# A two-layer graph attention kernel: the first x tile's product in one piece, an earlier head mask, and new orders for TensorE's and SyncE's lists

## The chip, the cores and the metric

The kernel runs on all 8 cores of one Trainium2 chip. Each core computes two of the sixteen graphs and talks to no other core. The metric is the device time of the slowest core, in microseconds (us). TensorE is called PE below, VectorE DVE, ScalarE ACT, GpSimd POOL and SyncE SP, as the profile does.

## The reference

Per graph: x is 1024 nodes by 512 features, adj a 1024 x 1024 mask of 0 and 1; there are 8 heads of 64 features.

```python
# layer 0
Wh_l = leaky_relu((x @ W_l).reshape(B, H, N, d), 0.2)
Wh_r = leaky_relu((x @ W_r).reshape(B, H, N, d), 0.2)
e    = Wh_l @ a + swapaxes(Wh_r @ a, 2, 3)
att  = softmax(where(adj[:, None] > 0, e, -9e15), axis=-1)
x    = layernorm(x + elu((att @ Wh_r).reshape(B, N, H * d)))
# layer 1
h    = einsum('bnf,hfo->bhno', x, W)
s1, s2 = einsum('bhno,ho->bhn', h, a1), einsum('bhno,ho->bhn', h, a2)
e    = leaky_relu(s1[..., :, None] + s2[..., None, :], 0.2)
attn = softmax(where(adj[:, None] > 0, e, -9e15), axis=-1)
x    = layernorm(x + transpose(attn @ h).reshape(B, N, H * d))
```

The term Wh_l @ a is the same along a row of the softmax and cancels, so W_l is not used by the kernel.

## The kernel before

Every engine runs a list written out by hand (the dictionary `ORDER`): an entry such as `project0*4` runs the next four pieces of the stage `project0`. Nothing is reordered at run time. An engine does its list from front to back and waits at semaphores, and the DMAs of one engine are issued in the order of its list.

A core has two graphs, b = 0 and b = 1, each in 8 tiles of 128 nodes. Tiles are counted through both graphs, 0 to 15.

**First layer.** SP loads W_r in four pieces (`load_w0`) and x transposed, tile by tile (`load_xt`). ACT rounds each tile to a high part `xT_hi` (`split_x`, L678), DVE makes the low part `xT_lo` (L877), and PE multiplies: per tile and per chunk k of four, three matmuls of 128 x 512 (`hi x hi`, `hi x lo`, `lo x hi`), 12 per tile. Tiles 0 and 1 are done together in `first0` (L1124 to L1144), while the weights still arrive: chunk 0 of both tiles with a few filler transposes between (`keep_busy`, L1120), then the other chunks in the order written in L1136. When chunk 3 of a tile is done the semaphore `projected` rises. Tiles 2 to 15 are `project0` (L1146): tile n waits for `xT_lo` of its tile and for the eviction of tile n-4 (`y_out`). ACT's `split_x` of tile n waits for `projected` of tile n-2, because `xT_hi` and `xT_lo` have two buffers. ACT's `leaky` (L687) evicts the product to `wh`; for a tile of the second graph it first waits until POOL has read that part of `wh` for the first graph (`xw0_ready`, POOL's `weigh0`, L569).

POOL's `weigh0` needs exp of the shifted scores. These need the greatest score per head: DVE `top0` reduces it, PE turns it (`turn_top0`, L1187), DVE makes a diagonal of it (L912), PE spreads it over the partitions (`spread_top0`, L1191), DVE subtracts (L922), and ACT takes the exponential (L710).

Between the tiles PE also prepares the second layer's weights: `turn_w1` and `turn_a` are transposes, and `weigh_w1` (L1172, four pieces k of 4 small matmuls, 8 instructions in the trace, into `ps_ax`) multiplies W by a1 and a2. Only after all four do ACT and DVE finish W (`low_w1`, semaphore `w1_ready`). SP's first `load_rows` and PE's first `sum0` wait for `w1_ready`.

`sum0` (L1193) is the masked sum over neighbours, 32 pieces of 16 matmuls. After it come ELU and layer norm per tile: ACT and DVE make the ELU, POOL adds the row tile of x (L582), DVE takes statistics, POOL the reciprocal root, ACT scales (`norm0`, L735).

**SP between the layers.** The four row buffers are in `x_res`. `load_rows` (L480) loads a tile of x once the store of the tile four before it has landed; `store_x1` (L489) stores the normalised tile to a scratch in HBM once ACT has made it; `load_x1` (L494) reads the scratch back with another assignment of nodes to partitions: it begins when all 8 stores of its graph have landed. `load_residual` (L503) loads the second layer's residual of graph 1 into slots that `split_x1` has freed: its piece 0 waits until PE has transposed tile 12 (`x_turned` 13).

**Second layer.** PE transposes a loaded tile (`split_x1`, L1215), ACT and DVE split it, `project1` multiplies by W (24 matmuls, L1229 to L1237). `turn_top1`/`spread_top1` spread the greatest score as above, `rows1` (L1248) turns the scores to rows, `spread` (L1261) spreads one head's scores with the matrix `pick`, DVE makes gates from it (L1037), `all1` (L1278) and `sums1` (L1302) are the masked sums.

**The head mask.** `pick` is a 0/1 matrix of 8 x 128 columns. POOL writes it in `pick_raw` with a memset and two selects (L547, L550), ACT copies it to `pick` (L696, `pick_ready`). `pick_raw` lies in `x_res[:, T + 2:T + 4]`, where two chunks of the raw W_r lie first, so POOL waits until DVE has read all of W_r (`w0_ready`), and SP's first `load_rows` waits for `pick_ready`, because the rows come into the same place.

Of the kernel before, what the change touches and what calls it, by code (L numbers as in the profile page):

```python
# [14 lines left out]
P = 128  # L15
# [71 lines left out]
        "load_w0 load_xt*2 load_w0*3 load_xt*4 load_w1 load_xt*10 load_rows*4 store_x1*4 load_rows*4 store_x1*4 "  # L87
        "load_rows*4 load_x1*8 store_x1*4 load_rows*4 store_x1*4 load_x1*8 load_residual*4 store1*2 load_residual*2 "
        "store1*2 load_residual*2 store1*12 "),
# [81 lines left out]
def program(nc, xT, x, adjT, W_r, a, W, a1, a2, out, x1_d):  # L171
    B, N, D = x.shape
    H, _, d = W.shape
    T = N // P
    TH = T // 2
    NH = N // 2
    KC = D // P
# [12 lines left out]
    with ExitStack() as ctx:  # L190
# [5 lines left out]
        x_res = sb("x_res", [P, T + TH, D], F32)  # L196
# [67 lines left out]
        pick_raw = x_res[:, T + 2:T + 4, :].rearrange("p a (h m) -> p (a h) m", m=P)  # L264
# [7 lines left out]
        xw_flat = xw[:, :, :, :].rearrange("p t a c -> p (t a c)")  # L272
        xw0 = [xw_flat[:, i * T * C:(i + 1) * T * C].rearrange("p (t c) -> p t c", t=T) for i in range(2)]
# [22 lines left out]
        w0_ready = sem("w0_ready")  # L296
# [163 lines left out]
        def _(sp):  # L460
# [19 lines left out]
            def load_rows(b, k):  # L480
                m = b * T + k
                if m == 0:
                    sp.wait_ge(w1_ready, 2)
                    sp.wait_ge(pick_ready, 1)
# [42 lines left out]
        def _(pool):  # L527
# [18 lines left out]
            pool.wait_ge(w0_ready, KC)  # L546
# [17 lines left out]
            def weigh0(b, h):  # L564
                n = b * T + h
                pool.wait_ge(p_ready, b + 1)
                if n - 1 > 0:
                    pool.wait_ge(xs0_ready, n - 1)
# [545 lines left out]
        def _(pe):  # L1114
# [9 lines left out]
            def first0(_, __):  # L1124
# [11 lines left out]
                for n, k in ((0, 1), (1, 1), (0, 2), (0, 3), (1, 2), (1, 3)):  # L1136
# [203 lines left out]
```

## Time and profile before

| | |
|---|---|
| runs | 392.08, 389.94, 391.46 us |
| median | 391.46 us |
| the profiled execution's own time | 388.21 us |
| its span on the slowest core (7) | 386.4 us |
| spans of the eight cores | 382.8 to 386.4 us |
| PE busy on core 7 | 368.7 us, 95% of the span |
| mean granted TensorE clock | 0.984 to 0.991 |

The own time of the profiled execution is 1.81 us more than its longest span. A time of a profile row is counted from the first instruction of that core, so rows of two cores are compared with care. "Idle before" is the time in which an engine stood still ahead of an instruction, with what ended it.

### The profile page before, as it was taken

Reading aid. Unit: us, or ns where it says so; the run is one execution under the profiler, and the core shown is the slowest. Engines: PE = TensorE matmul, PEld = TensorE weight load, DVE = VectorE, ACT = ScalarE, POOL = GpSimd, SP = SyncE. Lnnn points to the kernel's source line nnn. Section 1 sums busy time; section 2 is a strip of 40 time slices with the busy share of each in tenths; the row PEclk is TensorE's granted clock in tenths of the full one; section 3 lists DMA queues with packets and bytes.
Section 4 is the critical chain, followed back from the end, with each engine's and each line's share of the span. In section 5 each row is a group of like instructions: output and inputs, shape, how many; then the busy total and the mean of one; then the engine's idle time right before and its main releaser. Section 6 shows DMA issues by size and latency. Waiting matters only on the chain.

```text
span 386.4 us, 7925 instructions; the slowest of 8 cores (382.8 to 386.4 us)
## 1 busy us (share of the span) xinstructions
PE 368.7 (95%) x2827; PEld 355.7 (92%) x2827; DVE 305.4 (79%) x586; ACT 260.9 (68%) x737; POOL 265.4 (69%) x270
## 2 busy tenths in 40 slices
PE   7999999999998999999999999999999999999970
PEld 6788889999997998999999999999999999999970
DVE  2375788987857743248799899999999999998994
ACT  4464343167452664675656889699998888967994
POOL 2625388396734355533459799998998999988782
PEclk9999999999999999999999999999999999999995
DMA  7979857405187415230000000000000500000015
GB/s 197 227 215 253 223 144 228 154 2 174 59 233 244 165 67 180 83 90 20 2 2 2 3 0 3 0 2 3 1 2 29 179 13 27 31 2 1 2 71 203
DMA packets 19899, 34.11 MB, mean 88 GB/s; under 512 B 6034, under 2 KB 6034, under 8 KB 19860
## 3 DMA queue, kind: packets, MB, share of 16 engines
q1 hardware_dynamic: 17556, 25.21, 21.6%
q10 hardware_dynamic: 2304, 8.39, 7.7%
q8 instruction: 23, 0.38, 0.4%
q14 instruction: 16, 0.13, 0.1%
HBM read 25.20 MB, written 8.39 MB: 87 GB/s over the span
## 4 chain that ended last, share of the span: by engine, by line
PE 73%; DVE 12%; DMA 6%; ACT 3%; POOL 2%; issue 2%; SPq 0%; POOLq 0%; DVEq 0%; ACTq 0%
PE ps_four L1302 14%; PE ps_ax L1278 13%; PE ps_y L1302 13%; DVE gate L1037 7%; PE ps_y L1205 4%; PE ps_four L1153 3%; PE ps_four L1155 3%; PE ps_four L1154 3%; DMA x_res<-x_scratch 2%; PE ps_y L1237 2%; PE ps_y L1236 2%; PE ps_y L1235 2%; PE ps_y L1229 2%; PE ps_y L1231 2%; PE ps_y L1230 2%; ACT x_res L735 2%
## 5 line engine op out<-in xcount | busy, mean ns | idle before, releaser
L1037 DVE SCALAR_TENSOR_TENSOR gate<-ps_four,fac,at 128x512 fp32r<-128x512 f32 x256 | 171.8, 740 | 7.6 <-PE ps_y L1302 6.7
L1278 PE MATMUL ps_ax<-xs,at 128*128 128x260 f32 x512 | 72.4, 283 | 0.0
L1302 PE MATMUL ps_four<-xs,gate 128*128 128x260 f32 x512 | 68.4, 283 | 0.3 <-DVE gate L1037 0.3
L1302 PE MATMUL ps_y<-xs,gate 128*128 128x260 f32 x496 | 67.3, 282 | 0.0
L1278 PEld LDWEIGHTS ps_ax<-xs,at 128*128 128x128 f32 x512 | 66.9, 188 | 0.4
L1302 PEld LDWEIGHTS ps_four<-xs,gate 128*128 128x128 f32 x512 | 64.6, 188 | 0.8 <-DVE gate L1037 0.5
L1302 PEld LDWEIGHTS ps_y<-xs,gate 128*128 128x128 f32 x496 | 63.5, 188 | 0.5
L822 ACT ACTIVATE ax<-ps_ax,fac 128x130 f32<-128x130 f32 x128 | 40.6, 376 | 18.5 <-PE ps_ax L1278 18.2
L623 POOL TENSOR_TENSOR xs<-xw,xs 128x1040 fp32r<-128x1040 f32 x16 | 35.9, 2244 | 19.4 <-ACT xs L807 19.4
L640 POOL TENSOR_TENSOR ev<-ev,ax 128x520 f32<-128x520 f32 (+1 forms) x32 | 37.9, 1184 | 6.3 <-ACT ax L822 2.2
L637 POOL TENSOR_TENSOR ev<-ev 128x520 f32<-128x520 f32 (+1 forms) x32 | 34.9, 1091 | 4.9 <-ACT ev L843 4.9
L859 ACT ACTIVATE ev<-ev,rden 128x64 f32<-128x64 f32 x124 | 33.1, 355 | 2.6 <-DVE rden L1072 2.5
L582 POOL TENSOR_TENSOR x_res<-x_res,rows_in 128x512 f32<-128x512 f32 x16 | 21.4, 1353 | 19.1 <-DVE rows_in L959 10.8
L569 POOL TENSOR_TENSOR xw<-wh,frp 128x520 f32<-128x520 f32 x16 | 20.0, 1261 | 18.4 <-ACT frp L710 11.2
L735 ACT ACTIVATE x_res<-x_res,nbias,rstd 128x512 f32<-128x512 f32 x31 | 23.8, 809 | 11.5 <-DVE nbias L974 11.5
L561 POOL TENSOR_TENSOR rows_in<-wh,a_bc 128x512 f32<-128x512 f32 x16 | 21.7, 1369 | 13.8 <-DVE frp L890 7.2
L654 POOL TENSOR_TENSOR x_res<-x_res,ev 128x256 f32<-128x256 f32 (+1 forms) x32 | 23.1, 727 | 7.7 <-ACT ev L859 7.7
L840 ACT ACTIVATE ev<-ps_four,fac 128x130 f32<-128x130 f32 x64 | 21.8, 378 | 6.3 <-PE ps_four L1302 4.4
L617 POOL TENSOR_TENSOR xw<-hh,p 128x780 f32<-128x780 f32 x16 | 24.4, 1525 | 0.5
L678 ACT ACTIVATE xT_hi<-hh 128x512 fp32r<-128x512 f32 x16 | 10.1, 630 | 21.6 <-PE ps_four L1155 14.4
L1153 PE MATMUL ps_four<-w,xT_hi 128*128 128x512 f32 x56 | 22.7, 406 | 0.5 <-ACT wh L687 0.4
L877 DVE TENSOR_TENSOR xT_lo<-hh,xT_hi 128x512 fp32r<-128x512 f32 x16 | 12.4, 772 | 13.6 <-ACT xT_hi L678 13.5
(181 smaller groups left out, 829.3 us busy)
## 6 DMA issues: line engine op xcount, KB each, us to landing
hh<-adjT ACTq DMA_DIRECT2D x16, 512.0 KB, 5.1
x_res<-x_scratch SPq DMA_DIRECT2D x24, 256.0 KB, 3.3
hh<-xT SPq DMA_DIRECT2D x16, 256.0 KB, 5.4
x_res<-x SPq DMA_DIRECT2D x16, 256.0 KB, 4.6
x_scratch<-x_res SPq DMA_DIRECT2D x16, 256.0 KB, 2.1
out<-x_res SPq DMA_DIRECT2D x16, 256.0 KB, 2.1
x_res<-W_r SPq DMA_DIRECT2D x4, 256.0 KB, 6.2
x_res<-W SPq DMA_DIRECT2D x4, 256.0 KB, 7.2
```

The costliest lines, as they stand in the source:

```text
L617: pool.tensor_tensor(xw[:, 0:S, :, :], hh[b][:, 0:S, h, :].unsqueeze(2).broadcast_to([P, S, 2, C]), p12[b][:, 0:S, :, h].unsqueeze(3).broa ...
L623: pool.tensor_tensor(xs[:, n % Q, :, 1:4:2, :], xw[:, :, :, :], xs[:, n % Q, :, 0:4:2, :].bitcast(F32), ALU.subtract).then_inc(xs_ready, 1)
L637: pool.tensor_tensor(e[:, :, 0:2, :], e[:, :, 0:2, :], e[:, :, 2:4, :], ALU.add).then_inc(ev2_ready, 1)
L640: pool.tensor_tensor(e[:, :, 0:2, :], e[:, :, 0:2, :], ax[n // 2 % 2][:, 0:tiles(m), head, :, :], ALU.add).then_inc(ax_added, 1)
L654: pool.tensor_tensor(r, r, ev[m % EV][:, 0:tiles(m), 3, 0:d], ALU.add).then_inc(res_ready, 1)
L735: act.activation(r, r, ACT.Identity, scale=rstd[i][:, c:c + 1], bias=nbias[i][:, c:c + 1]).then_inc(normed, 1)
L822: ins = act.activation(ax[j % 2][:, i, e, :, :], ps_ax[:, e * 2 * C:(e + 1) * 2 * C].rearrange("p (a c) -> p a c", a=2), ACT.Copy, scale=f ...
L859: ins = act.activation(e[:, i, 3, 0:d], e[:, i, 2, 0:d], ACT.Copy, scale=rden[m % EV][:, i:i + 1])
L1037: ins = dve.scalar_tensor_tensor(out=gate[m % 2][:, u, :], in0=ps_b[m % 2], scalar=fac[b][:, 0, u, h:h + 1], in1=at32[:, u, half * NH:(hal ...
L1153: pe.matmul(y, hi[:, k, :], w0_hi[:, k, :], start=(k == 0), stop=False)
L1278: mm = pe.matmul(ps_ax[:, 0:4 * C], at32[:, u, c * P:(c + 1) * P], xs[:, s:s + 2, u, 2:4, :].rearrange("p s a c -> p s (a c)"), start=(u = ...
L1302: mm = pe.matmul(gated_sum(M)[:, 0:4 * C], gate[m % 2][:, u, i * P:(i + 1) * P], xs[:, (b * H + h) % Q, u, :, :].rearrange("p a c -> p (a ...
```

## The change

It has four parts and adds no instruction to any engine.

1. `first0`: after chunk 0, the order of (tile, chunk) is (0,1) (0,2) (0,3) (1,1) (1,2) (1,3). Before, chunk 1 of tile 1 stood second.
2. `pick_raw` is put into `xw` (where POOL's `weigh0` later writes). POOL makes it without waiting for `w0_ready`, SP's first `load_rows` no longer waits for `pick_ready`, and POOL's first `weigh0` does.
3. PE's list. First layer: `weigh_w1` 0 to 3 stood after `project0` of tiles 9, 10 (behind `turn_top0`), 11 and 12; now 0, 1 and 2 stand together behind `turn_top0`, ahead of `spread_top0`, and 3 follows `project0` of tile 11. Second layer: `split_x1` of tile 9 goes ahead of `spread_top1`; `rows1` 0 and 1 and `spread` 0 go some pieces later; two neighbours change place at tiles 2 and 4.
4. SP's list. `load_rows` of tile 4 goes ahead of `store_x1` of tile 3, that of tile 8 ahead of the store of tile 7, those of 12, 13 and 14 ahead of the store of 11. `load_x1` of tiles 6 and 7 goes behind the store of 11, ahead of `load_rows` of 15. `load_residual` 0 goes ahead of `load_x1` of tiles 13, 14 and 15.

```diff
-        "first0 project0*3 turn_w1*2 project0 turn_w1*2 turn_a project0*4 weigh_w1 project0 turn_top0 weigh_w1 "
-        "spread_top0 project0 weigh_w1 project0 weigh_w1 project0*2 sum0*2 project0 sum0*5 turn_top0 sum0 spread_top0 "
+        "first0 project0*3 turn_w1*2 project0 turn_w1*2 turn_a project0*5 turn_top0 weigh_w1*3 "
+        "spread_top0 project0 weigh_w1 project0*3 sum0*2 project0 sum0*5 turn_top0 sum0 spread_top0 sum0*22 split_x1 "
...
-        "project1*2 split_x1 turn_top1 spread_top1 split_x1 project1 rows1 split_x1*2 project1 spread project1 split_x1 "
-        "rows1 project1 split_x1 project1 split_x1*2 project1 all1 spread project1*2 sums1*2 all1 spread sums1 all1 "
+        "split_x1 turn_top1 split_x1 spread_top1 project1 split_x1*2 rows1 project1 split_x1 project1*2 split_x1 rows1 "
+        "spread project1 split_x1*2 project1 all1 spread project1*2 sums1*2 all1 spread sums1 all1 sums1*4 all1 spread "
...
-        "load_w0 load_xt*2 load_w0*3 load_xt*4 load_w1 load_xt*10 load_rows*4 store_x1*4 load_rows*4 store_x1*4 "
-        "load_rows*4 load_x1*8 store_x1*4 load_rows*4 store_x1*4 load_x1*8 load_residual*4 store1*2 load_residual*2 "
+        "load_w0 load_xt*2 load_w0*3 load_xt*4 load_w1 load_xt*10 load_rows*4 store_x1*3 load_rows store_x1 load_rows*3 "
+        "store_x1*3 load_rows store_x1 load_rows*3 load_x1*6 store_x1*3 load_rows*3 store_x1 load_x1*2 load_rows "
+        "store_x1*4 load_x1*5 load_residual load_x1*3 load_residual*3 store1*2 load_residual*2 store1*2 load_residual*2 "
...
-        pick_raw = x_res[:, T + 2:T + 4, :].rearrange("p a (h m) -> p (a h) m", m=P)
+        pick_raw = xw_flat[:, 0:H * P].rearrange("p (h m) -> p h m", m=P)
...
                 if m == 0:
                     sp.wait_ge(w1_ready, 2)
-                    sp.wait_ge(pick_ready, 1)
...
-            pool.wait_ge(w0_ready, KC)
             pool.memset(pick_raw, 0.0).then_inc(pick_raw_ready, 1)
...
                 pool.wait_ge(p_ready, b + 1)
+                if n == 0:
+                    pool.wait_ge(pick_ready, 1)
...
-                for n, k in ((0, 1), (1, 1), (0, 2), (0, 3), (1, 2), (1, 3)):
+                for n, k in ((0, 1), (0, 2), (0, 3), (1, 1), (1, 2), (1, 3)):
```

## Rows read from the trace of the kernel before

**Rows 1.** The page, busy time by engine, core 7.
```profile
PE 368.7 (95%) x2827; PEld 355.7 (92%) x2827; DVE 305.4 (79%) x586; ACT 260.9 (68%) x737; POOL 265.4 (69%) x270
```

**Rows 2.** Spans and granted clock of the cores, the two longest.
```profile
core 3: 386.4 us, clock 0.989
...
core 7: 386.4 us, clock 0.984
```

**Rows 3.** What PE waited for, core 7: total us, times, longest.
```profile
PE ps_four L1130 <- ACT xT_hi L678: 1.6, 1, 1.6
...
PE ps_ax L1191 <- DVE top_diag L912: 0.6, 1, 0.6
PE ps_four L1153 <- ACT wh L687: 0.4, 1, 0.4
PE ps_four L1302 <- DVE gate L1037: 0.3, 1, 0.3
```

**Rows 4.** What PE waited for longest on core 3.
```profile
PE ps_xt L1215 <- DMA x_res<-x_scratch: 1.7, 1, 1.7
```

**Rows 5.** PE's timeline at the end of `first0`, core 7: start, us, instruction.
```profile
13.38 0.40 PE L1142 MATMUL ps_four<-w,xT_hi 128*128 128x512 f32 x1
...
15.48 0.40 PE L1142 MATMUL ps_four<-w,xT_hi 128*128 128x512 f32 x1
15.99 0.50 PE L1153 MATMUL ps_four<-w,xT_hi 128*128 128x512 f32 x1
```

**Rows 6.** DVE's timeline, the low part of tile 2, core 7.
```profile
15.24 0.69 DVE L877 TENSOR_TENSOR xT_lo<-hh,xT_hi 128x512 fp32r<-128x512 f32 x1 [4.33 <-ACT xT_hi L678]
```

**Rows 7.** POOL's timeline, the mask's memset, core 7.
```profile
10.97 0.95 POOL L547 MEMSET x_res<- 128x1024 f32 x1 [7.89 <-DVE w L872]
```

**Rows 8.** DVE's timeline, an adjacency tile beside POOL's `weigh0`, and a low part, core 7.
```profile
46.78 1.35 DVE L883 TENSOR_SCALAR at<-hh 128x1024 fp32r<-128x1024 int32 x1 [0.62 <-DMA hh<-adjT]
...
51.92 0.68 DVE L877 TENSOR_TENSOR xT_lo<-hh,xT_hi 128x512 fp32r<-128x512 f32 x1
```

**Rows 9.** PE's timeline around `weigh_w1`, core 7.
```profile
40.73 0.96 PE L1177 MATMUL ps_ax<-a_cols,x_res 128*128 128x16 f32 x8
41.53 0.48 PE L1153 MATMUL ps_four<-w,xT_hi 128*128 128x512 f32 x1
41.85 0.40 PE L1154 MATMUL ps_four<-w,xT_hi 128*128 128x512 f32 x1
...
48.44 0.96 PE L1177 MATMUL ps_ax<-a_cols,x_res 128*128 128x16 f32 x8
49.81 0.47 PE L1153 MATMUL ps_four<-w,xT_hi 128*128 128x512 f32 x1 [0.41 <-ACT wh L687]
```

**Rows 10.** The chain to that wait: POOL's `weigh0` and ACT's `leaky`, core 7.
```profile
46.52 2.53 POOL L569 TENSOR_TENSOR xw<-wh,frp 128x520 f32<-128x520 f32 x2 [5.64 <-ACT frp L710]
...
49.09 0.57 ACT L687 ACTIVATE wh<-ps_four 128x512 f32<-128x512 f32 x1
```

**Rows 11.** The chain that ended last, core 3, its DMAs between the layers: start, us.
```profile
91.66 5.58 DMA x_res<-x
...
107.20 3.22 DMA x_scratch<-x_res
...
110.94 9.21 DMA x_res<-x_scratch
```

**Rows 12.** DVE's timeline, the low part of tile 8, second layer, core 7.
```profile
152.64 0.67 DVE L985 TENSOR_TENSOR xT_lo<-ps_xt,xT_hi 128x512 fp32r<-128x512 f32 x1
```

**Rows 13.** PE's timeline: product of tile 8, transposes of tiles 12 and 13, core 7.
```profile
153.41 0.36 PE L1229 MATMUL ps_y<-w,xT_hi 128*128 128x256 f32 x1
...
163.78 0.60 PE L1215 MATMUL ps_xt<-ident,x_res 128*128 128x128 f32 x4
...
167.58 0.60 PE L1215 MATMUL ps_four<-ident,x_res 128*128 128x128 f32 x4
```

**Rows 14.** Loads of L500 issued from 152 to 160 us, core 3.
```profile
DMA to landing us min/median/max: 2.7/2.8/3.0
```

More of the change, by code:

```diff
@@ L86 @@
     "sync": (
-        "load_w0 load_xt*2 load_w0*3 load_xt*4 load_w1 load_xt*10 load_rows*4 store_x1*4 load_rows*4 store_x1*4 "
-        "load_rows*4 load_x1*8 store_x1*4 load_rows*4 store_x1*4 load_x1*8 load_residual*4 store1*2 load_residual*2 "
-        "store1*2 load_residual*2 store1*12 "),
[4 rows of a table added]
 }
```

23 rows, old and new, of the table ORDER are left out of this document.

## The prediction

> **What bounds the kernel now.** I read the busy times first: TensorE (PE) is busy 95% of the span, no other engine over 79% [rows 1]. So what counts is PE's idle time, and the list of cores says whose: cores 3 and 7 are last at 386.4 us [rows 2]. Third, what PE waited for. Core 7 waits 1.6 us for the second x tile, 0.6 us at `spread_top1`, 0.4 us in `project0` and 0.3 us at a gate [rows 3]. Core 3 has a wait of another kind: 1.7 us at the first transpose of the second layer, for a load from the scratch [rows 4]. Last, the timelines around the edited pieces. Because PE is full from the first layer on, a microsecond that it saves early should reach the end, if the transfers between the layers follow.
>
> **First product in one piece.** Before, tile 0 ends with the twelfth matmul ahead of the last three; three matmuls follow tile 0's last one. Now its last one is the ninth of the eighteen, the one at 13.38 us, instead of the twelfth. Matmuls here are 0.23 us apart ((15.48 - 13.38) / 9 [rows 5]), so ACT can start on tile 2 three matmuls, 0.70 us, earlier, and DVE's low part, which begins at 15.24 and ends at 15.93 [rows 6], ends at 15.23. PE is through with `first0` at 15.48 + 0.23 = 15.71 and starts the next product at 15.99 [rows 5]: a gap of 0.28 us, which closes, since 15.23 lies before 15.71. Gain 0.28 us. More can't come of it: the other 0.42 us is spare. The weights of chunks 2 and 3 must be there three matmuls, 0.7 us, sooner. They are: POOL, which waits for the last low part of W_r, starts its memset at 10.97 [rows 7], and that chunk's first matmul would now be the seventh, near 12.9.
>
> **The early mask.** POOL does the memset at 10.97 [rows 7] while nothing waits, and it moves to the start of POOL's work. SP's dropped wait was always met, as `w1_ready`, beside it, comes behind the last `weigh_w1`, and POOL's new wait before `weigh0` at 46.52 [rows 10] is met as well. Cost nothing. What it can hurt is DVE's first two low parts, which POOL now runs beside. The nearest row is DVE's adjacency tile beside `weigh0`: 1.35 us [rows 8], about twice a low part's 0.68 [rows 8], so at most 2 x 0.7 = 1.4 us. PE waits 1.6 us for the second tile behind these [rows 3], which hides it. Bounds 0 and, if that cover were gone as on a core whose tile comes early, 1.4 us, on a core that isn't the slowest; I take 0.
>
> **The four `weigh_w1`.** One piece takes 41.53 - 40.73 = 0.80 us of PE [rows 9]. Before, PE is free at 48.44 + 0.80 = 49.24 and the product of tile 12 starts at 49.81: 0.57 us lost, of which 0.41 is listed as a wait for ACT's `leaky` of tile 8 [rows 9]. That one stands at the end of a chain: `spread_top0`, DVE, exp, POOL's `weigh0` 46.52 (two in 2.53, one 1.27), ACT's rounding, `leaky` at 49.09 [rows 10]. Now one more `weigh_w1` stands ahead of that product. PE comes there at 49.24 - 0.28 + 0.80 = 49.76.
> Is `leaky` done then? `spread_top0` now stands behind three `weigh_w1` instead of one, and one fewer precedes `turn_top0`: by PE's count it is 0.80 later, less 0.28. But DVE was busy with a low part when it came before, so POOL's start moves by about 0.2 us only (my estimate), and it has 0.3 us to spare: its first piece ends at 46.52 + 1.27 = 47.79 [rows 10], while ACT stands until the adjacency tile is through at 46.78 + 1.35 = 48.13 [rows 8], because it issues the next one's load first. `leaky` ends between 49.4 and 49.85; I take 49.6 and no wait. So 0.57 us is filled. Bounds: 0.4 us to 0.57 us filled.
> Two changes from `weigh_w1` to a product fall away (four before, two now). Each costs 41.85 - 41.53 - 0.23 = 0.09 us [rows 9]: 0.18 us more.
> The next product, tile 13, would start at 49.76 + 2.88 = 52.64 (12 matmuls and the restart). Its low part comes at 51.92 + 0.68 = 52.60 before [rows 8], and some 0.2 earlier now. That is tight: if the chain slips by 0.3 us, 0.1 to 0.3 us is lost again. `w1_ready` can only come earlier, so `sum0` isn't held by it.
> Sum of the first layer: 0.28 + 0.57 + 0.18 = 1.03 us, between 0.5 and 1.1.
>
> **Second layer's list.** `split_x1` of tile 9 fills PE's 0.6 us wait at `spread_top1` [rows 3]. But the product of tile 8 that follows starts at 153.41 [rows 13], right after its low part at 152.64 + 0.67 = 153.31 [rows 12], and DVE makes that part behind the same diagonal. The wait moves behind `spread_top1`; gain 0. `rows1` and `spread` move by a few pieces inside the same sum of PE work; DVE's first gates stand behind `rows1` 1 in DVE's unchanged list, and PE arrives there at the same time within 0.2 us. Gain 0, bounds -0.2 and +0.4.
>
> **SP's list.** Three things move. First, `load_rows` of tile 4 waits for the store of tile 0, not for the issue of the store of tile 3. On core 3 it was issued and under way from 91.66 and took 5.58 us [rows 11]; it gains at most 0.4 us, and POOL then waits for nothing else. Second, `load_rows` of tile 8 goes ahead of the store of tile 7. SP stands at the landing of the store of tile 4, so the store of tile 7, under way at 107.20 on core 3 [rows 11], goes out about 0.4 us later, and the scratch load behind it too. The two cancel. Third, `load_x1` of 6 and 7 leave the burst of eight. The load of tile 0 took 9.21 us on core 3 [rows 11], against 2.8 us for loads outside a burst [rows 14], so core 3's wait of 1.7 us may shrink: between 0 and 1.7 us. I take 0 for the likeliest case, because core 7 has no such wait [rows 3] and stays at its own sum.
>
> **The sum.** Core 7: 386.4 - 1.03 = 385.4. Core 3 has the same gaps in the first layer and lands at 385.4 too, or earlier if its load wait shrinks. The profiled execution took 388.21 us, 1.81 more than the span, so 387.2 us. The median of the runs is 391.46, 3.25 above the profiled execution, which I carry along unchanged: 391.46 - 1.0 = 390.5 us, 0.26% faster. A difference under 0.5%, 2.0 us, can't be told from none in this kernel, whose three runs span 2.1 us.
>
> **Rivals.**
> *Likeliest (0.58):* the gaps close as above and nothing else moves: 390.5, its own range 389.7 to 391.2.
> *The scratch burst (0.20).* The 3.25 us between the profiled execution and the median could be longer waits of the kind in [rows 4]: they depend on transfers and differ from core to core. If two loads less in the burst take such waits away, the runs gain up to 1.0 + 3.25: 387.2; half of it gives 388.8. For it: 9.21 us against 2.8 us [rows 11, 14]. Against it: the load that is late is the first of the burst, and those taken out stand behind it.
> *The store behind the load (0.10).* A row load of 256 KB is now ahead of the store of tile 7, and the scratch load waits for that store's landing. If the store waits for the load's data it lands later by up to 5.58 - 3.22 = 2.4 us more [rows 11], of which core 3 would keep all, having no slack: +0.4 + 2.4 - 1.0 = +1.8: 393.3 at worst, and 392.1 at half of it. Against it: store and load go in opposite directions.
> The Trainium skill's page "DMA: Bandwidth & Descriptors", section "Queues, rings and completion order", says that each DMA engine takes the descriptors of one queue in ring order. By that rule the store does stand behind the load, and taking later loads out of the burst doesn't help its first one on the same core. No row of before has such a pair, so it lowers the chance of the rival above, and raises this one.
> *The other side: tile 13's load behind the residual (0.06).* `load_residual` 0 waits until PE has transposed tile 12, and `load_x1` of tile 13, 14 and 15 now stand behind it; before, none of them waited for tile 12. It was transposed at 163.78 [rows 13] and now comes one product, about 3 us, sooner, with the products of tiles 10 and 11 between it and the transpose of tile 13 at 167.58 [rows 13]. So about 2 x 3.0 = 6.0 us stay, less 0.6 for two issues: 5.4 us. A load takes 2.8 to 3.0 us there [rows 14], so nothing waits. If it took the 9.21 us of the burst, PE would stand 3.8 us: -1.0 + 3.8 = +2.8: 394.3. It decides from 5.4 us on.
> *The change doesn't do it (0.06).* The chain of `leaky` slips, the low part of tile 13 is late, and the gap only moves on: 391.0 to 391.5.
>
> **How the numbers follow.** Faster by over 0.5% (under 389.5): most of the burst rival, 0.18, and 0.04 of the likeliest. Slower by over 0.5% (over 393.4): the residual, 0.06, and 0.03 of the store rival. The rest, 0.69, is no change that can be told. The range takes in half of the burst rival and the worst of the store rival, as no more than 2 in 10 should lie outside: 388.3 to 393.0.
>
> **What would show it.** In the profile after: the first `project0` starts with no gap behind `first0`; no wait for `leaky` before tile 12's product, and no new one at tile 13's; PE gets from the second x tile's first matmul to `sum0` in about 1.0 us less; the 0.6 us at `spread_top1` is now a wait for the low part of tile 8; the wait on the scratch load on the odd cores. The prediction is wrong if `project0` of tile 13 waits, if a DMA wait at L1215 appears on core 7 or grows on core 3, or if the transpose of tile 13 waits.

## The result: 0.77% slower

| | before | changed |
|---|---|---|
| median, first chip | 390.83 us (389.94 to 392.08, 6 runs) | 393.55 us (393.21 to 395.18, 6 runs) |
| ratio to before | | 1.0077 [1.0053, 1.0101] |
| profiled execution: own time, longest span | 388.21, 386.4 (core 7) | 395.18, 393.4 (core 6) |
| the changed kernel again, second time | 388.34 (35 runs) | 390.14 (12 runs), 1.0050 [1.0027, 1.0074] |
| again, third time | 388.71 (23 runs) | 390.09 (12 runs), 1.0030 [1.0013, 1.0048] |

The forecast was 390.5 us with a range of 388.3 to 393.0, most of its chance on no difference that can be told. The kernel is slower each of the three times, by an amount that differs; the second and the third time were on two different chips.

Brackets are 95% intervals throughout. Slow executions, in which cores of one die ran at a clearly lower clock (393 to 425 us, of before too), are left out of the ratios and of the counts below.

### The profile page after: what moved, and what is told of

Its sections match the earlier page's. It is cut to its first block, busy times and chain, and to the rows that moved or that the text cites. A ratio compares the mean times of both kernels' runs of the same rounds, so it can differ in the third digit from the quotient of the medians.

```text
span 393.4 us, 7925 instructions; the slowest of 8 cores (389.1 to 393.4 us)
## 1 busy us (share of the span) xinstructions
PE 376.5 (96%) x2827; PEld 362.7 (92%) x2827; DVE 308.5 (78%) x586; ACT 260.6 (66%) x737; POOL 263.7 (67%) x270
## 4 chain that ended last, share of the span: by engine, by line
PE 79%; DVE 11%; DMA 4%; issue 2%; ACT 2%; POOL 1%; POOLq 0%; SPq 0%; DVEq 0%; ACTq 0%
PE ps_four L1303 13%; PE ps_ax L1279 12%; PE ps_y L1303 12%; PE ps_y L1206 7%; DVE gate L1038 6%; PE ps_four L1154 4%; PE ps_four L1155 4%; PE ps_four L1156 4%; PE ps_ax L1206 3%; PE ps_y L1238 2%; PE ps_y L1237 2%; PE ps_y L1230 2%; PE ps_y L1236 2%; PE ps_y L1232 2%; PE ps_y L1231 2%
## 5 line engine op out<-in xcount | busy, mean ns | idle before, releaser
L560 POOL TENSOR_TENSOR rows_in<-wh,a_bc 128x512 f32<-128x512 f32 x16 | 20.6, 1298 | 26.3 <-ACT wh L688 17.1
L878 DVE TENSOR_TENSOR xT_lo<-hh,xT_hi 128x512 fp32r<-128x512 f32 x16 | 13.4, 836 | 14.9 <-ACT xT_hi L679 14.8
L1154 PE MATMUL ps_four<-w,xT_hi 128*128 128x512 f32 x56 | 23.8, 424 | 0.0
```

Source lines behind the costliest of these rows:

```text
L1154: pe.matmul(y, hi[:, k, :], w0_hi[:, k, :], start=(k == 0), stop=False)
```

## The profile after

Busy times of the slowest core, core 6, against [rows 1], and the list of cores (span, mean granted clock), of which three stand here, against [rows 2]:

```profile
PE 376.5 (96%) x2827; PEld 362.7 (92%) x2827; DVE 308.5 (78%) x586; ACT 260.6 (66%) x737; POOL 263.7 (67%) x270
```

```profile
core 0: 389.1 us, clock 0.971
...
core 4: 391.8 us, clock 0.960
...
core 6: 393.4 us, clock 0.960
```

PE has as many instructions as before and is busy 7.8 us longer, and the span is 7.0 us longer. So the time didn't go into waiting: the same matmuls take longer. The mean granted clock of the eight cores went from 0.984 to 0.991 down to 0.960 to 0.971. Worked out from these means, core 6 lost (1 - 0.960) x 393.4 = 15.7 us of clock and core 7 of before (1 - 0.984) x 386.4 = 6.2 us: 9.5 us more, enough for the whole difference. The two profiled executions stand further apart than the kernels do: 395.18 us is the slowest of the six of the changed kernel, 388.21 us is faster than all six of before, and the medians differ by 2.7 us.

What PE waited for on core 6, against [rows 3, 4] (total us, times, longest):

```profile
PE ps_xt L1216 <- DMA x_res<-x_scratch: 1.3, 1, 1.3
PE ps_four L1135 <- DVE xT_lo L878: 1.0, 1, 1.0
...
PE ps_four L1131 <- ACT xT_hi L679: 0.2, 1, 0.2
PE ps_y L1230 <- DVE xT_lo L986: 0.2, 1, 0.2
```

Most lines of code stand one line further down than before. The waits for ACT's `leaky` and for the diagonal are gone on this core, and 0.2 us for the low part of tile 8 has come, as forecast (cores 1 to 3 wait 0.2 us for each of the two). The first transpose of the second layer waits 1.3 us for its scratch load, as it did for 1.7 us on core 3 before. None of these waits is longer than the longest of before.

The clock is what changed, and a table of stretches shows where. The columns are the stretch in us, its length, then busy time (instructions) of PE, PEld, DVE, ACT and POOL, then the granted clock, the DMA share and GB/s. First core 6 of the changed kernel:

```profile
12.00:16.00 4.00, 4.00 (x19) 3.25 (x18) 0.69 (x1) 1.37 (x3) 1.03 (x1) 1.00 1.10 232
16.00:30.00 14.00, 14.00 (x67) 11.70 (x65) 7.21 (x9) 7.94 (x12) 2.56 (x3) 0.85 0.62 159
...
39.00:47.00 8.00, 8.00 (x41) 6.92 (x40) 6.80 (x11) 2.24 (x4) 2.46 (x2) 0.82 0.91 238
48.00:54.00 6.00, 6.00 (x26) 4.96 (x26) 2.28 (x4) 2.62 (x6) 3.53 (x3) 0.72 0.44 150
...
137.00:146.00 9.00, 9.00 (x70) 9.00 (x69) 5.58 (x12) 5.66 (x13) 6.82 (x7) 0.84 0.29 85
```

And core 7 of the kernel before, same stretches:

```profile
12.00:16.00 4.00, 3.88 (x18) 2.84 (x16) 0.69 (x1) 1.15 (x3) 2.31 (x3) 1.00 1.07 288
16.00:30.00 14.00, 14.00 (x71) 11.52 (x72) 8.19 (x10) 8.81 (x13) 3.80 (x4) 1.00 0.75 207
...
39.00:47.00 8.00, 8.00 (x46) 6.83 (x45) 6.58 (x12) 1.82 (x4) 2.27 (x3) 1.00 0.84 241
48.00:54.00 6.00, 5.59 (x33) 4.85 (x32) 3.21 (x6) 4.26 (x9) 4.28 (x4) 1.00 0.35 105
...
137.00:146.00 9.00, 8.90 (x75) 8.70 (x74) 3.69 (x10) 6.28 (x15) 5.73 (x9) 1.00 0.28 105
```

PE is full in all stretches of the changed kernel and full or nearly so in those of before. Before, the clock is 1.00 in all of them (2.4 GHz). After, it is 0.82 to 0.85 in three. Read per us, it is 0.81 for most of each of these, a step between the two levels of 1.2 and 2.4 GHz. In the fourth, from 48 us on, it is down to half, 1.2 GHz, for 3.4 of the six us. By the table of single us of all cores, each loss taken as 1 minus the granted clock, times its length:

* **A, near 16 to 35 us, at 0.81:** all eight cores, 2.8 us lost on cores 0 to 3, 2.0 to 2.5 on cores 4 to 7.
* **B, near 134 to 152 us, at 0.81:** all eight cores, 2.8 us lost on cores 0 to 3, 1.4 on cores 4 to 7. Cores 4 to 7 have more and shorter ones at 0.81, near 39 to 47, 61 to 66, 155 to 159 and 171 to 178 us; the row 39 to 47 above is one of these.
* **C, near 46 to 53 us, at half clock:** seven of the eight cores, 1.7 us lost on five and 3.4 us on two.

No core of the kernel before has A, B or C in its profile. Stretch C, in PE's timeline of core 6 (start, us, instruction), against [rows 9]:

```profile
44.98 3.03 PE L1178 MATMUL ps_ax<-a_cols,x_res 128*128 128x16 f32 x24
47.86 0.37 PE L1192 MATMUL ps_xt<-top_diag,ones_sq 128*128 128x8 f32 x2
48.09 0.48 PE L1154 MATMUL ps_four<-w,xT_hi 128*128 128x512 f32 x1
...
49.50 0.63 PE L1156 MATMUL ps_four<-w,xT_lo 128*128 128x512 f32 x1
49.93 0.63 PE L1154 MATMUL ps_four<-w,xT_hi 128*128 128x512 f32 x1
```

The three `weigh_w1` are now one run of 24 matmuls of 16 columns. Behind it, the matmuls of the product stand 49.93 - 49.50 = 0.43 us apart instead of 0.23. No wait ends this: PE is full, only slow.

The start, core 6, against [rows 5 to 7]:

```profile
3.03 0.95 POOL L546 MEMSET xw<- 128x1024 f32 x1
...
4.12 2.58 POOL L549 TENSOR_SCALAR_AFFINE_SELECT xw<-xw 128x1024 f32<-128x1024 f32 x2
...
4.72 1.03 DVE L873 TENSOR_TENSOR w<-x_res,w 128x512 fp32r<-128x512 f32 x1 [4.72 <-ACT w L672]
...
5.68 1.57 DVE L878 TENSOR_TENSOR xT_lo<-hh,xT_hi 128x512 fp32r<-128x512 f32 x1
...
7.31 0.50 PE L1135 MATMUL ps_four<-w,xT_lo 128*128 128x512 f32 x1 [1.00 <-DVE xT_lo L878]
```

```profile
15.27 0.39 PE L1143 MATMUL ps_four<-w,xT_hi 128*128 128x512 f32 x1
15.49 0.39 PE L1154 MATMUL ps_four<-w,xT_hi 128*128 128x512 f32 x1
```

Beside POOL's two selects (the memset is over at 3.98 us) DVE's first two subtractions take 1.03 and 1.57 us instead of the 0.69 us that both took on core 7 of before, and PE waits 1.0 us for the second, which is the low part of tile 0. The Trainium skill's page "GPSIMD Engine Reference", section "Specifications", says that GpSimd shares SBUF interfaces with VectorE, with contention for VectorE instructions with two SBUF inputs. By that rule this is to be expected, and the rows agree. At the end of `first0` the product of tile 2 follows with no gap.

Between the layers, tile 13's transpose on core 2 (core 3: 0.74 us), against [rows 13]:

```profile
171.39 0.66 PE L1216 MATMUL ps_four<-ident,x_res 128*128 128x128 f32 x4 [0.58 <-DMA x_res<-x_scratch]
```

## The experiments

**A count used below.** The cores that have a stretch at 0.81 always have it in neighbouring pairs (0/1, 2/3, 4/5, 6/7), and it takes both clocks of the pair down, while half clock comes mostly on single cores. So I count the pairs whose two mean granted clocks are both 0.9825 or less, over all runs of a kernel ("low pairs"). The changed kernel on the first chip has 24 of 24. The kernel before, in the runs beside the experiments on four chips and five occasions, has 5 of 576. The count was chosen after the first traces, and its bound is by eye. It misses about half: in the profiled executions 19 pairs have a stretch at 0.81, and 9 of them are low pairs (cores 4 and 5 of b_fm, 15 us at 0.81, read 0.983 and 0.984). One pair without such a stretch is counted, with half clock on both cores (4 and 5 of b_four). So a count of 0 says that such stretches are rare, not that there are none, and the stretches of each profile are told too.

### The parts alone, and the changed kernel again

**r_after**, the changed kernel as it is, on one chip with the next three.

> The changed kernel once more, unchanged, on the chip of the other runs of this group. Theory W (three weigh_w1 in a row let the clock fall to half behind them): the stretch at 0.5 behind spread_top0 is there again, and the time is 2 to 3 us above before. Theory C (the chip or session grants less, whatever the kernel): before shows the same mean granted clock as this one, and the two times differ by under 1 us.

1.0050 [1.0027, 1.0074]; 16 of 48 low pairs, against 1 of 140 of the kernel before beside it, so it isn't that this chip grants less to any kernel. Its profile has B on cores 2 and 3, a short A on 6 and 7, C on cores 0 and 2.

**b_weigh**, only the first-layer part of PE's list:

```diff
-turn_a project0*4 weigh_w1 project0 turn_top0 weigh_w1 spread_top0 project0 weigh_w1 project0 weigh_w1 project0*2
+turn_a project0*5 turn_top0 weigh_w1*3 spread_top0 project0 weigh_w1 project0*3
```

> Before, with the first-layer part of PE's list as changed (three weigh_w1 behind turn_top0, the fourth behind tile 11) and nothing else. Theory W: a stretch at half clock follows the three, and this alone gives 1.0 to 3 us over before. My prediction's own step: 0.6 to 0.8 us faster, no stretch at 0.5. Theory S (SP's new order is what costs): same as before within 0.5 us.

1.0039 [1.0014, 1.0064]; 1 of 48 low pairs, but 12 of 96 cores at 0.980 or less (2 of 280 before). Its profile has C on cores 4 and 6 and no stretch at 0.81. Core 4, whose span of 388.2 us is the longest:

```profile
40.00:47.00 7.00, 7.00 (x44) 6.07 (x42) 6.19 (x10) 1.62 (x3) 1.85 (x2) 1.00 0.83 241
47.00:51.00 4.00, 4.00 (x15) 3.34 (x14) 1.48 (x3) 1.38 (x3) 2.16 (x2) 0.57 0.68 234
51.00:55.00 4.00, 4.00 (x23) 3.42 (x22) 1.94 (x4) 2.17 (x4) 1.66 (x2) 1.00 0.16 67
```

15 matmuls in the four us behind the run of small ones, 23 in the next four.

**a_weigh**, the reverse: the changed kernel with the four `weigh_w1` back in their old places.

> The changed kernel with the four weigh_w1 put back between the products as in before, all else changed. Theory W: no stretch at half clock near 46 us, and the time comes back to before within 0.7 us. Theory S: stays 2 to 3 us over before. Theory M (the early mask stalls the start): stays 1 us or more over before.

1.0033 [1.0010, 1.0056]; 11 of 48 low pairs. C is gone from all cores; A is on cores 0 to 3, B on cores 2 to 5. So the run of small matmuls brings C, and A and B come from something else. The time didn't come back to within 0.7 us of before, as the theory wanted: C isn't the whole loss.

**b_mask**, only the early mask (`pick_raw` in `xw`, waits moved):

> Before, with the early head mask alone (memset and selects at the start of POOL's work, in xw). Theory M: DVE's first two low parts take about 1.0 and 1.6 us instead of 0.7, PE waits for the low part of tile 0, and the start is 0.5 to 1 us longer: 0.5 to 1 us over before. The prediction's step: the longer low parts lie behind the load of tile 1, 0 to 0.2 us.

1.0011 [0.9993, 1.0030]; 0 of 48 low pairs. By its interval it can cost up to 1.2 us.

**b_first, b_sync, b_rest, b_four**, on another chip: only the order in `first0`; only SP's list; only the second-layer part of PE's list; and the run of small matmuls made longer, all four in a row:

```diff
# b_four, against before
-turn_a project0*4 weigh_w1 project0 turn_top0 weigh_w1 spread_top0 project0 weigh_w1 project0 weigh_w1 project0*2
+turn_a project0*5 turn_top0 weigh_w1*4 spread_top0 project0*4
```

> Before, with the new order of the (tile, chunk) pairs in first0 alone. Theory L1 (this part brings the stretches at 0.81 of the clock near 20 us): the profile shows such a stretch on some pairs of cores, and the time is 1 to 2 us over before. The prediction's own step: 0.3 us faster, no such stretch.

1.0007 [0.9986, 1.0028]; 0 of 44 low pairs.

> Before, with SP's new list alone. Theory L2 (SP's order brings the stretches at 0.81): stretches near 133 us and 1 to 2 us over before. Theory N (SP's order is harmless, and the burst of six saves the waits for the scratch load): 0 to 0.5 us faster, no DMA wait at the first transpose on the odd cores.

1.0081 [1.0059, 1.0104], as much as the whole change, and neither theory foresaw it. 0 of 24 low pairs, and no stretch at 0.81 in its profile. On all eight cores the transpose of tile 13 waits, 0.5 to 2.5 us. Core 7, the longest at 388.4 us, then its loads between 161 and 170 us, then the stretch at the wait:

```profile
161.70 0.60 PE L1216 MATMUL ps_xt<-ident,x_res 128*128 128x128 f32 x4
...
168.20 1.11 PE L1216 MATMUL ps_four<-ident,x_res 128*128 128x128 f32 x4 [2.54 <-DMA x_res<-x_scratch]
```

```profile
x_res<-x_scratch SPq DMA_DIRECT2D x5, 256.0 KB, 5.5
```

```profile
167.00:171.00 4.00, 2.80 (x13) 2.81 (x14) 0.99 (x2) 0.60 (x1) 1.57 (x2) 0.58 0.43 141
```

The loads there, the residual's and those behind it, take 5.5 us to land (median) instead of 2.8 [rows 14]. And this core pays twice: from 167.6 us, in its wait, the clock is at half for 3.4 us, and the four transposes take 1.11 us instead of 0.60. The other seven cores have the wait alone.

> Before, with the second-layer part of PE's list alone. Theory L3 (it brings the stretches at 0.81 near 133 us, since two products of the second layer now follow each other before tile 4's transpose): such stretches on some pairs and 1 to 2 us over before. The prediction's step: same within 0.3 us, the wait of 0.6 us at spread_top1 turned into a short one for the low part of tile 8.

1.0002 [0.9988, 1.0015]; 0 of 44 low pairs.

> Before, with all four weigh_w1 in a row behind turn_top0. Theory W: more cores than with three show a stretch at half clock behind them, of 1.7 or 3.3 us lost each, and the time is 2 to 3.5 us over before (three in a row gave 1.6). If the row of small matmuls were not what lets the clock fall: as with three, or 0.8 us faster.

1.0075 [1.0056, 1.0095], against 1.0039 for three in a row. In its profile four cores have C, and two of them lose 3.4 us.

### Two parts together

```diff
# b_fm: before, first0's order and the early mask
# b_rs: before, SP's list and the second-layer part of PE's list
# b_wrs: b_rs and the first-layer part of PE's list
# a_resid: the changed kernel, one entry of SP's list back
-load_x1*5 load_residual load_x1*3 load_residual*3
+load_x1*8 load_residual*4
```

> The kernel before with the new order in first0 and the early mask together. Each alone left the time where it was (ratios 1.0007 and 1.0011), and in the runs of neither was there a pair of neighbouring cores whose granted clocks were both 0.9825 or less (0 of 44 and 0 of 48 pairs), while the changed kernel had 16 of 48 and the one with three parts 11 of 48. Theory P (pairs): the stretch at clock 0.81 near 20 us comes from these two parts together, as they are the only edited ones that run before 40 us; then some 2 to 4 of 40 to 48 pairs are at 0.9825 or less, the profile may show a stretch at 0.81 between 16 and 37 us on two neighbouring cores, and the ratio is 1.002 to 1.003. Rival (chance): the stretches are a state of the chip that has nothing to do with these parts; 0 or 1 pair, ratio 1.000 to 1.002.

1.0029 [1.0013, 1.0045]; 11 of 48 low pairs (before, same chip and time: 4 of 120). Its profile has A on cores 0, 1, 4 and 5, and no B. Two parts whose cost alone couldn't be told from nothing (1.0007 and 1.0011) cost 0.29% together. By the times alone that could still be their sum; what neither had alone is A.

> The kernel before with the second-layer part of TensorE's list and SyncE's new list together. SyncE's list alone cost 0.81%, the second-layer part alone nothing. Theory L (late load): the list of SyncE alone lost because the load of tile 13 stands behind the residual's piece 0, which waits until tile 12 is transposed; with the new list of TensorE tile 12 is transposed about 3 us sooner, so the wait at the transpose of tile 13 shrinks from 0.5 to 2.5 us to 0 to 0.8 us and the ratio from 1.008 to 1.001 to 1.004. Rival (the burst and the stores): the cost of SyncE's list is elsewhere, in the loads and stores between the layers; the ratio stays at 1.007 to 1.010. For the clock: theory P expects a stretch at 0.81 near 133 to 150 us on some pairs of cores, since the tail of the first layer and the first transposes are then without a wait; the rival expects none.

1.0006 [0.9990, 1.0021]; 6 of 44 low pairs. The loss of SP's list is gone: at the transpose of tile 13 seven cores don't wait and core 3 waits 0.3 us. Its profile has B on cores 0 to 3, and no A. Core 7 at tile 12 and 13, then core 2 in B, then core 2 of before in the same stretch:

```profile
160.62 0.60 PE L1216 MATMUL ps_xt<-ident,x_res 128*128 128x128 f32 x4
...
166.91 0.60 PE L1216 MATMUL ps_four<-ident,x_res 128*128 128x128 f32 x4
```

```profile
131.00:138.00 7.00, 7.00 (x55) 7.00 (x54) 3.81 (x8) 3.88 (x10) 5.20 (x6) 0.83 0.18 48
```

```profile
131.00:138.00 7.00, 7.00 (x61) 7.00 (x60) 4.30 (x10) 4.05 (x10) 4.76 (x6) 1.00 0.11 41
```

> The changed kernel with one entry of SyncE's list moved back: load_residual 0 behind load_x1 of tiles 13, 14 and 15, as before. Theory L: the waits of 0.3 to 0.7 us at the transpose of tile 13 go; where the rest of the loss is the clock (half behind the three weigh_w1, 0.81 in stretches), the time falls by 0.3 to 0.7 us only, ratio to the kernel before 1.003 to 1.004 against 1.005 for the changed kernel on another chip. Rival (the residual is the main cause): the time falls to that of the kernel before, 1.000 to 1.002.

1.0043 [1.0027, 1.0060]; 11 of 24 low pairs, A and B in its profile, no wait at tile 13. The late load is not the main cause.

> The changed kernel without its two parts at the start: the order in first0 and the late mask are those of before; TensorE's and SyncE's lists are the new ones. Theory P: no stretch at 0.81 before 40 us, some near 133 to 150 us, 3 to 8 of 48 pairs at 0.9825 or less, and the half clock behind the three weigh_w1 stays; ratio 1.003 to 1.005. Rival (the parts at the start cause both stretches, because they shift the cores against each other): no pair at 0.9825 or less, ratio 1.004 from weigh_w1 alone. A third outcome, 1.008 or more, would say that the start's two parts gave something back.

1.0037 [1.0019, 1.0055]; 10 of 48 low pairs. Its profile has B on cores 0 to 5 and C on four cores, and no A.

So A comes only where `first0`'s order and the mask stand together (after, r_after, a_weigh, b_fm, a_resid), and B, in the thirteen profiles so far, only where SP's list and PE's second-layer part do.

### What brings A and B, and whether it can be undone

I looked for what b_fm has that b_mask and b_first lack. It is in the us before A. In the profile of before, and in that of b_mask, every core has a gap of 0.1 to 0.8 us between 12 and 16 us, at the end of `first0`. In b_first three cores still have one; five have none, cores 0 and 1 among them, and have no A either. In b_fm, a_weigh, r_after, a_resid and after, the 40 cores of five profiles, none has a gap from 12 us to the start of A. My account of it, which no run tests: the early mask makes PE wait up to 1.0 us for the low part of tile 0, so that the low part of tile 2 has time to be ready, and the order of `first0` takes the rest. Does the gap matter? The most direct test puts one back with a wait:

```diff
# b_fmgap: b_fm, and in project0
                 for k in range(KC):
+                    if n == 2 and k == 1:
+                        pe.wait_ge(xT_hi_ready, 4)
# b_rs67: b_rs, and SP's loads of tiles 6 and 7 back in the burst
-load_x1*6 store_x1*3 load_rows*3 store_x1 load_x1*2 load_rows
+load_x1*8 store_x1*3 load_rows*3 store_x1 load_rows
# b_rsw: b_rs, and the first swap in PE's second-layer part undone
-split_x1*2 project1 split_x1 project1*2 split_x1 project1
+split_x1*2 project1 split_x1 project1 split_x1 project1*2
# b_two: before, two weigh_w1 in a row
-project0*4 weigh_w1 project0 turn_top0 weigh_w1 spread_top0 project0 weigh_w1
+project0*5 turn_top0 weigh_w1*2 spread_top0 project0 weigh_w1
```

> The kernel before with the new order in first0 and the early mask, and with one wait more on TensorE: inside the product of tile 2, ahead of its chunk 1, until ACT has rounded tile 3. In the profiles of the kernel before and of the one with the early mask alone every core has a gap of 0.1 to 0.7 us between 12 and 16 us, at the end of first0; with the two parts together no core has one, and 11 of 48 pairs of cores had clocks of 0.9825 or less. Theory G (gap): it is the closed gap that lets the 0.81 stretch come, so a gap of about 0.4 us put back by a wait keeps it away: no pair or one at 0.9825 or less, no stretch between 16 and 37 us in the profile, ratio 1.000 to 1.002 although TensorE stands longer. Rival (the mask's or the order's own work): the wait changes nothing of it, 6 to 14 of 48 pairs, and the time is 0.4 us longer still, ratio 1.003 to 1.005.

1.0007 [0.9995, 1.0020], 0 of 48 low pairs, and no stretch at 0.81 in its profile. Core 4 of b_fm, then core 4 of b_fmgap with its new gap:

```profile
13.00:17.00 4.00, 4.00 (x19) 3.26 (x18) 1.07 (x2) 1.83 (x4) 1.20 (x1) 1.00 1.17 307
17.00:25.00 8.00, 8.00 (x37) 6.75 (x36) 4.20 (x5) 5.46 (x8) 2.43 (x2) 0.82 1.05 295
```

```profile
13.00:17.00 4.00, 3.71 (x17) 2.71 (x16) 0.82 (x2) 1.58 (x2) 1.19 (x1) 1.00 1.14 301
17.00:25.00 8.00, 8.00 (x40) 6.58 (x39) 4.31 (x5) 5.32 (x8) 2.41 (x2) 1.00 1.08 294
```

```profile
14.06 0.39 PE L1157 MATMUL ps_four<-w,xT_lo 128*128 128x512 f32 x1
14.74 0.50 PE L1155 MATMUL ps_four<-w,xT_hi 128*128 128x512 f32 x1 [0.29 <-ACT xT_hi L678]
```

PE stands 0.29 us and then does 40 instead of 37 matmuls in the next 8 us. This core has the longest of the new gaps; one other has 0.17 us and six have 0.1 us or less. One wait more left the kernel no slower than before, and perhaps faster than b_fm, though the two intervals overlap.

> The kernel before with the second-layer part of TensorE's list and SyncE's new list, but load_x1 of tiles 6 and 7 back in the burst of eight. With them moved (ratio 1.0006) the profile had stretches at 0.81 from 131 us on in two pairs of cores, 6 of 44 pairs in all runs; the loads under way at 128 to 132 us moved 250 GB/s there against 60 to 120 GB/s before. Theory T (traffic beside a full TensorE): the two loads that now come at that time set the stretch off; with them back there is no stretch near 131 us, 0 or 1 pair, ratio 0.999 to 1.001. Rival: the stretch comes from the order of TensorE's pieces and stays, 3 to 9 of 48 pairs, ratio 1.000 to 1.002.

0.9995 [0.9983, 1.0008]; 0 of 40 low pairs, no B.

> The kernel before with the second-layer part of TensorE's list and SyncE's new list, but the first swap of neighbours in TensorE's list undone: the transpose of tile 4 stands again ahead of the product of tile 2 instead of behind it. The swap puts two products in a row from 125.5 to 131.3 us, and the stretch at 0.81 begins at 131 to 132 us. Theory S (the swap): with it undone the stretch near 131 us goes, 0 or 1 of 48 pairs, ratio 0.999 to 1.001. Rival T (traffic): the stretch stays, 3 to 9 of 48 pairs, ratio 1.000 to 1.002.

0.9992 [0.9979, 1.0005]; 0 of 48 low pairs, no B. The two theories excluded each other, and both runs came out clean. So either B needs both, the traffic and the two products in a row, or this chip hardly falls to 0.81 at that place. The same doubt hangs over b_fmgap, which ran on this chip while b_fm had run on another. What speaks for the gap there is that b_mask, with a gap on every core, was clean on a chip on which the changed kernel and a_weigh had A; b_first says little, as five of its cores had no gap.

> The kernel before with two of the four weigh_w1 in a row behind turn_top0, ahead of spread_top0, and the other two after the products of tiles 11 and 12. Three in a row cost 0.39%, four 0.75%, by half clock behind them on some cores. Theory W (length of the run of small matmuls): two in a row, about 1.7 us, are followed by no half clock more often than before; the 0.4 us wait that two of eight cores had at tile 12 goes; ratio 0.999 to 1.001, and this is the one version that might beat the kernel before. Rival (the place, behind turn_top0 and ahead of spread_top0, not the number): 1.002 to 1.004, and core clocks of 0.980 or less in about 1 of 10 cases.

1.0017 [1.0001, 1.0033]. Its profile has C on cores 6 and 7, 1.7 us each, although the run of small matmuls is only 16 long (1.86 us); core 6 also waits 0.67 us right behind the run, core 7 doesn't. My theory that two in a row cost nothing is probably wrong, by an interval that only just leaves out 1: two, three and four in a row cost 0.17%, 0.39% and 0.75%, on three chips.

Last, all three put right in the changed kernel, beside the changed kernel itself:

```diff
# a_fix, against the changed kernel
-turn_a project0*5 turn_top0 weigh_w1*3 spread_top0 project0 weigh_w1 project0*3
+turn_a project0*4 weigh_w1 project0 turn_top0 weigh_w1 spread_top0 project0 weigh_w1 project0 weigh_w1 project0*2
# and the edits of b_fmgap and b_rsw
```

> The changed kernel with its three costs undone and all else kept (new order in first0, early mask, SyncE's new list, TensorE's second-layer part): the four weigh_w1 back in their old places; the wait for ACT's rounding of tile 3 ahead of chunk 1 of tile 2's product; the transpose of tile 4 ahead of the product of tile 2 again. Theory G+S+W (closed gap, swap, run of small matmuls): no pair of cores at 0.9825 or less, no stretch at 0.81, no half clock at 45 to 51 us; ratio 0.998 to 1.001. Rival (something else in the changed kernel costs too): ratio 1.002 to 1.004, pairs at 0.9825 or less.

0.9989 [0.9967, 1.0012]; 0 of 48 low pairs.

> The changed kernel itself on the same chip, as the measure for a_fix, since chips differ in how often the clock falls. All theories: ratio 1.004 to 1.008, 10 to 25 of 48 pairs at 0.9825 or less, stretches at 0.81 near 17 to 37 us and near 131 to 151 us on some pairs of cores, half clock behind the three weigh_w1 on one to three cores. If it showed none of them here, the comparison with a_fix would say nothing.

1.0030 [1.0013, 1.0048]; only 3 of 44 low pairs, fewer than I expected, and no stretch at 0.81 in its profile, though C on cores 2 (3.4 us, span 390.4, the longest) and 3. So a_fix gives the whole loss back, and on this occasion what it gives back was hardly A or B: the profile shows C, and 14 of 88 cores are at 0.980 or less, against none of 96 in a_fix. That the wait and the swap keep A and B away isn't shown by it, since the changed kernel itself had few of them here. No version beats the kernel before by more than its interval.

## Why the prediction was wrong, step by step

* **What bounds the kernel:** PE, full nearly throughout, was right. The step from there that failed is "a microsecond that it saves early should reach the end": it holds at one clock. Here a fuller PE was granted less clock, which no term of the sum had: where the sum had 1.03 us gained, core 6 lost 9.5 us more of clock than core 7 of before.
* **First product in one piece, 0.28 us:** the gap closes. From the second tile's first matmul to the product of tile 2, cores without other trouble take 5.84 to 5.87 us (cores 0 to 2 of r_after) instead of 6.40 (cores 0, 3 and 6 of before): some 0.55 us less, of which 0.29 is the gap on core 0; the rest lies in chunk 0 of the second tile, whose matmuls follow each other more closely. But the second tile itself starts later (next point), so that nothing is left of it: the product of tile 2 starts at 13.77 us on core 0 of r_after and at 13.57 on core 0 of before. And the closed gap is what goes with stretch A.
* **The early mask, 0:** alone it can't be told from 0 (1.0011, at most 1.0030). Its contention was in the bounds, but the cover was mis-read. The 1.6 us wait for the second tile is core 7's; the other seven cores of before wait 0 to 1.1 us there. Now the low part of tile 0 holds them, and the second tile's first matmul starts at 7.90 us on core 0 of r_after, where it was 7.16 on core 0 of before. That this delay would help to take away the last gap behind `first0` I didn't see.
* **The four `weigh_w1`, 0.57 + 0.18 us gained:** the largest failed step, in two ways. First, the 0.57 us were those of core 7. Core 3 had the same, and the other six had no such wait (core 0, tile 12: 45.97 to 46.78 and on). From the first `project0` to `sum0` undisturbed cores went from 42.57 us (core 0 of before) to 42.49 (core 1 of r_after): 0.08 us, where the sum had 0.75. Second, I priced the moved pieces and not what follows them: 1.7 or 3.4 us at half clock on some cores, +0.39% alone.
* **Second layer's list, 0:** right alone (1.0002); part of the wait moved to the low part of tile 8, 0.2 us, and 0.2 of the 0.6 us at `spread_top1` stayed on most cores (seven of b_rs), so some 0.2 us is filled.
* **SP's list, 0:** right together with PE's new list (1.0006). The wait for the scratch load on the odd core stayed (1.3 us on core 6), so the burst rival is out. The rival of the other side had the mechanism: alone it costs 0.81%. It had the load's time too short, 2.8 to 3.0 us; behind the residual the loads took 5.5 us on core 7 of b_sync and 5.6 us on core 2 of the changed kernel. So in the changed kernel the margin of 5.4 us is used up on two cores, which wait 0.6 and 0.7 us. The store rival has no sign: b_rs keeps the row load ahead of the store, and costs nothing that can be told. It asked whether a store waits for the load ahead of it; a cost of 2.4 us is excluded, the order itself isn't seen.
* **What was foretold to show:** no gap behind `first0`, no wait for `leaky`, the low part of tile 8: right. `sum0` 1.0 us sooner: wrong, on core 0 it takes 51.71 us to get there instead of 48.98, with A and C on the way. On a core with neither (core 1 of r_after) it is 48.33, 0.6 us sooner from the second tile, but no sooner from the start: 56.22 us against 56.14 on core 0 of before.

What stays open: what sets off a stretch at 0.81 exactly. Closing the gap at 13 to 16 us goes with A in five of the six profiles that have it closed on all cores (not in a_again), and even there on 24 of 40 cores, so it may allow A and doesn't force it; B has no gap before it in any kernel, and came only with two parts together. How often each comes differs from chip to chip and from time to time (24 of 24, 16 of 48 and 3 of 44 for the same kernel).

## What to carry to other kernels

When all cores keep TensorE full, read the granted clock beside the waits, of every core and us: a filled gap can be paid back in clock. Don't group small matmuls behind each other; leave them one at a time between wide ones, even at the price of a restart each. And before a wait of one core goes into the sum, see how many cores have it.

## What the runs showed of the hardware

* **Half clock behind narrow matmuls.** Runs of 16, 24 and 32 matmuls with 16 columns keep PE 100% busy by the profile, and yet on some cores the clock goes to half behind them (on cores 4 and 7 of the changed kernel already in the run's last us), for 1.7 or about 3.4 us of loss: on 2 of 8, 19 of 48 and 4 of 8 cores in the profiles. From 38 us to the fall PE stood still for 0.1 us or less on 22 of these 25 cores; the other three had a wait of 0.65 to 1.4 us (core 0 of r_after, core 6 of b_two, core 3 of a_again). With one piece of 8 at a time, as before, it is 2 of 96 cores (in b_rest and b_rs), and both of these had waits of PE beside the piece, one of 1.4 us and two of 0.5 us. Behind waits alone it appears too (core 7 of before at 8 to 12 us, clock 0.57 there).
* **A third level.** 0.81 of the full clock, for 3.5 to 15 us, on neighbouring cores together. The Trainium skill's page "TensorE: Matmul & The Clock Gate", section "Seeing it yourself", names a peak-current limiter that takes a die to 13/16 (81.2%) of its clock once three of its cores run dense matmuls. The level agrees. The rule would have put the kernel before at 0.81 too, as all its cores run dense, and the runs show it nearly free of it; and in the profiles here cores fell in pairs, each at its own time, not a die as one.
* **The order in one engine's list makes another's harmless.** SP's list is +0.81% with the old list of PE and, on another chip, +0.06% with the new one.
